# A one-layer vision tower: attention pipelined over four groups, expert weight splits moved later, slots filled from a table

**Profiler page.** The page is one execution under the profiler, slowest core; times in us unless marked ns, Lnnn a source line. Parts: engine busy times, 40 slices in busy tenths (PEclk is TensorE's granted clock), DMA queues, the critical chain, the costliest instruction groups (busy, mean ns, idle before and its releaser), DMA issues.

```text
span 382.6 us, 8404 instructions
## 1 busy us (share of the span) xinstructions
PE 319.6 (84%) x2770; PEld 251.4 (66%) x2771; DVE 212.2 (55%) x516; ACT 153.1 (40%) x361; POOL 77.3 (20%) x129
## 2 busy tenths in 40 slices
PE   4389677687777686999937999999999999999982
PEld 3378566576566466999924777777777777777750
DVE  0157788998999576776532444444444434444430
ACT  0113478887989423334412223233322323333220
POOL 5510010100110000057600113121121313122131
PEclk9879986986989688799967999999999999999995
DMA  7940066766674720038950121312222231322121
GB/s 258 390 166 2 1 195 200 208 215 183 191 231 130 231 73 4 0 96 271 287 109 27 27 43 27 55 27 41 41 41 41 29 53 27 42 41 41 15 21 22
DMA packets 27748, 39.25 MB, mean 103 GB/s; under 512 B 5969, under 2 KB 20177, under 8 KB 27601
## 3 DMA queue, kind: packets, MB, share of 16 engines
q1 hardware_dynamic: 19680, 25.42, 22.9%
q0 software_dynamic: 5456, 9.25, 11.9%
q10 hardware_dynamic: 2592, 4.33, 3.2%
HBM read 28.57 MB, written 10.42 MB: 102 GB/s over the span
## 4 chain that ended last, share of the span: by engine, by line
PE 56%; DVE 15%; DMA 9%; POOL 5%; issue 5%; ACT 5%; ACTq 1%; SPq 1%; POOLq 0%; DVEq 0%
PE bank L853 14%; PE bank L855 14%; PE bank L854 14%; PE bank L1072 5%; POOL slots_x L356 5%; DMA stage<-in_L_ffn_w 4%; DVE experts L221 3%; DMA hres<-in_pos 3%; PE bank L865 2%; DVE stats L547 2%; PE bank L1039 1%; ACT experts L217 1%; PE bank L939 1%; DVE hres L543 1%; DMA fw<-slots_x 1%
## 5 line engine op out<-in xcount | busy, mean ns | idle before, releaser
L853 PE MATMUL bank<-experts,fw 128*128 x350 | 104.7, 299 | 3.6 <-DVE fw L821 1.9
L855 PE MATMUL bank<-experts,fw 128*128 x350 | 104.5, 299 | 0.0
L854 PE MATMUL bank<-experts,fw 128*128 x350 | 104.5, 299 | 0.0
L366 POOL DMA_INDIRECT out<-fw,meta x25 | 38.8, 1553 | 149.1 <-DVE fw L812 149.1
L804 DVE SCALAR_TENSOR_TENSOR fw<-bank,fw 128x352 f32<-128x352 f32 x50 | 26.2, 524 | 50.7 <-ACT fw L516 50.7
L853 PEld LDWEIGHTS bank<-experts,fw 128*128 128x128 f16 x350 | 34.4, 98 | 20.9 <-issue 10.3
L516 ACT ACTIVATE fw<-bank 128x352 f32<-128x352 f32 x50 | 23.1, 463 | 61.5 <-PE bank L855 61.5
L855 PEld LDWEIGHTS bank<-experts,fw 128*128 128x128 f16 x350 | 34.5, 99 | 12.4
L854 PEld LDWEIGHTS bank<-experts,fw 128*128 128x128 f16 x350 | 34.5, 98 | 11.2
L521 ACT ACTIVATE fw<-bank 128x512 f16<-128x512 f32 x25 | 14.9, 597 | 57.8 <-PE bank L1072 57.8
L865 PE MATMUL bank<-experts 128*128 128x256 f32 x108 | 28.6, 423 | 5.6 <-DMA experts<-in_w_proj 5.6
(11 more groups left out here) (161 smaller groups left out, 531.1 us busy)
## 6 DMA issues: line engine op xcount, KB each, us to landing
stage<-in_L_ffn_w SPq DMA_DIRECT2D x24, 352.0 KB, 4.0
experts<-in_patches SPq DMA_DIRECT2D x9, 384.0 KB, 10.7
fw<-slots_x SPq DMA_DIRECT2D x25, 128.0 KB, 2.0
slots_x<-xh POOLq DMA_DIRECT2D x8, 397.5 KB, 5.0
stage<-in_L_ffn_w SPq DMA_DIRECT2D x8, 384.0 KB, 3.3
xh<-in_L_ffn_w SPq DMA_DIRECT2D x6, 352.0 KB
xh<-in_L_ffn_w SPq DMA_DIRECT2D x6, 256.0 KB
hres<-in_pos ACTq DMA_DIRECT2D x3, 384.0 KB, 12.1
```

Of the source, the lines that this page charges most:

```text
L366: pool.indirect_dma_start(acc, bass.IndirectOffsetOnAxis(meta[:, b, E:E + 1].bitcast(I32), 0), ysb[:, b % 2, :], None, compute_op=ALU.add) ...
L853: t.matmul(psum, stat(0), lo, start=first, stop=False)
L854: t.matmul(psum, stat(0), hi, start=False, stop=False)
L855: return t.matmul(psum, stat(1), hi, start=False, stop=last)
```

**Starting point.**

| | us |
|---|---|
| median of 3 runs | 383.28 (383.09 to 383.35) |
| the profiled execution | 384.38 |
| its span, first to last instruction | 382.6 |

**Computes.**

```python
q = proj(Wq) * d ** (-0.5)            # 16 heads of 16; each image attends to itself
s = jnp.einsum('bhqd,bhkd->bhqk', q, k)
attn = 1.0 + s + 0.5 * s * s          # no exponential
attn = jnp.where(causal, attn, 0.0)
o = jnp.einsum('bhqk,bhkd->bhqd', attn, v)
z = jnp.sum(attn, axis=-1, keepdims=True) + EPS
y = (o / z).transpose(0, 2, 1, 3).reshape(b, t, dim) @ Wo.T
...
scores = jax.nn.softmax(xt @ gate_w.T, axis=-1)
topk_w, topk_i = jax.lax.top_k(scores, K)       # K = 2 of E = 8 experts
for e in range(E):
    y = y + comb[:, e:e + 1] * _swiglu(xt, w1[e], w2[e], w3[e])   # 256 -> 704 -> 256
y = y + _swiglu(x, sw1, sw2, sw3)               # shared expert, 256 -> 384 -> 256
```

**Change tried.** It has these parts.

- **Front.** The positions move from ScalarE's queue to SyncE's, each behind patches 1, 4 and 7. Only three attention matrices are split, one tile earlier. The first three expert chunks are split behind tiles 6 to 8. The first projection no longer waits for the turning of tile 8.
- **Attention, four groups in flight.** q and k are written once, in float32, by ScalarE (`qk_ev`); the scores are 8 float32 products, one on each of four row groups in turn, instead of 24 float16 ones. v goes to VectorE. The small constant of the sum comes from a 109th row in v and in the scores, so one operation of `o_norm` goes. The output is kept in float32 and copied once, by VectorE (`oT_ev`). TensorE's order in group g is scores(g), turn_o(g-3), project(g+1), by_query(g-2), values(g-1). The hardware loops go. Only five chunks are split in the attention.
- **Second layer norm.** The output projection is float32 with unsplit weights. Tiles 0 to 3 are projected between the steps of the last groups. Each normed tile is written to DRAM by GpSimd (`x2d`).
- **Weight splits.** Of 48 chunks 3 are split in the front, 5 in the attention, 19 in shared tiles 2 to 8 (2, 3, 3, 3, 3, 3, 2), and 21 in blocks 0 to 6, three in each. The third staging buffer lies over the last three normed tiles, so chunk 8 is loaded only when these are written out.
- **Slot table.** Instead of 18 scatters, VectorE builds a table (`tabulate`), TensorE sums it with 18 float32 products (`slot_table`), and VectorE reads off each slot's row and weight. The part of `tabulate` left out below forms, for each half of the 18 choices, two products of 9 x 25 elements. GpSimd gathers the rows of a block straight from `x2d`, four blocks ahead. The cleared slots, the scatters, `meta` and SyncE's loads of blocks go.
- **Blocks.** TensorE's list is unrolled. A block b under 8 waits until the chunks of expert b are split.

```diff
+CHUNKS = E * 6
+IN_FRONT = 3
+IN_ATTENTION = 8
+IN_SHARED = (0, 0, 2, 3, 3, 3, 3, 3, 2)
+IN_BLOCK = 3
+AHEAD = 4
...
+        def load_chunk(sp, i):
+            if i >= 3:
+                sp.wait_ge(s("w_lo"), i - 2)
...
+            for i in range(IN_ATTENTION, CHUNKS):
+                if i == IN_ATTENTION:
+                    sp.wait_ge(s("x2_out"), 16 * TILES)
+                    sp.wait_ge(s("x2_f"), TILES)
+                load_chunk(sp, i)
...
         @block.gpsimd
...
+            for T in range(TILES):
+                pool.wait_ge(s("xh2_s"), T + 1)
+                pool.dma_start(x2d[tokens(T), :], xh2[:, T, :]).then_inc(s("x2_out"), 16)
...
+            pool.wait_ge(s("row_s"), 1)
+            for b in range(AHEAD):
+                gather(b)
...
             for b in range(BLOCKS):
...
+                if b + AHEAD < BLOCKS:
+                    pool.wait_ge(s("bx_tr"), b + 1)
+                    gather(b + AHEAD)
...
         @block.scalar
...
+            for g in range(GROUPS):
+                squares(g, g % 2)
+                if g < GROUPS - 1:
+                    qk_ev(g + 1, (g + 1) % 2)
+                if g >= 1:
                     o_evict(g - 1)
+                if g % 2 == 1 and IN_FRONT + g // 2 < IN_ATTENTION:
+                    chunk_hi(act, IN_FRONT + g // 2)
...
+            for b in range(E - 1):
+                silu(b)
+                bx_hi(b + 1)
+                for i in chunks_in("block", b)[:-1]:
+                    chunk_hi(act, i)
+                h_hi(b)
+                chunk_hi(act, chunks_in("block", b)[-1])
...
         @block.vector
...
+            for g in range(GROUPS):
+                if g >= 1:
+                    v_ev(g, g % 2)
+                if g % 2 == 0 and g >= 2 and IN_FRONT + g // 2 - 1 < IN_ATTENTION:
+                    chunk_lo(dve, IN_FRONT + g // 2 - 1)
+                masked(g, g % 2, 0)
+                if g >= 3:
+                    oT_ev(g - 3, GT)
+                for r in range(1, 4):
+                    masked(g, g % 2, r)
+                if g >= 2:
+                    o_norm(g - 2, g % 2)
...
+            def tabulate():
+                J = 2 * TILES
+                dve.wait_ge(s("ramp_s"), 1)
+                step(v.scalar_tensor_tensor(gate_b, slotf.unsqueeze(2).to_broadcast([P, J, BLOCKS + 1]), 1 / P,
+                                            bidx[:, :].unsqueeze(1).to_broadcast([P, J, BLOCKS + 1]), ALU.mult, ALU.is_ge))
+                step(v.tensor_reduce(blks, gate_b[:, :, 1:], AX.X, ALU.add))
+                step(v.scalar_tensor_tensor(place, blks, -float(P), slotf, ALU.mult, ALU.add))
+                step(v.tensor_tensor(gate_b[:, :, 0:BLOCKS], gate_b[:, :, 0:BLOCKS], gate_b[:, :, 1:], ALU.subtract))
...
+                for j in range(J):
+                    v.tensor_scalar(hot_p[:, j, :], places, place[:, j:j + 1], None, ALU.is_equal).then_inc(s("hot_s"), 1)
...
             choose_experts()
             g_mul(0)
-            slot_weights()
             count_tokens()
+            place_tokens()
+            tabulate()
             shared_tile(0)
-            place_tokens()
+            blocks_experts()
             shared_tile(1)
-            blocks_experts()
+            rows_of_slots()
             for T in range(2, TILES):
                 shared_tile(T)
+                for i in chunks_in("shared", T):
+                    chunk_lo(dve, i)
             bx_lo(0)
...
+            for b in range(E - 1):
                 mul(b)
                 bx_lo(b + 1)
+                chunk_lo(dve, chunks_in("block", b)[0])
                 if b:
+                    y_ev(b - 1, (b - 1) % 2, 16 * (b - 2) if b > 2 else None)
+                chunk_lo(dve, chunks_in("block", b)[1])
                 h_lo(b)
+                chunk_lo(dve, chunks_in("block", b)[2])
...
         @block.tensor
...
+                for c in range(DC):
+                    for r in range(4):
+                        rows = slice(32 * r, 32 * r + 32)
+                        ins = t.matmul(bank[2 + r][0:GT, 2 * c * GT:2 * (c + 1) * GT], qk[rows, a, 4 + c, :],
+                                       qk[rows, a, c:c + 3:2, :], start=True, stop=True)
...
             def up(b):
                 e = expert_of(b)
+                if b < E:
+                    pe.wait_ge(s("w_lo"), 6 * b + 6)
                 pe.wait_ge(s("bx_lo"), b + 1)
```

More of the change, by code:

```diff
@@ L124, in vit_moe @@
         rz = sb("rz", [P, 2, HEADS])
-        zz = sb("zz", [P, 2, HEADS])
         small = [0]
@@ L197, in staged @@
-        def staged(c, late):
-            return (stage[:, 0], stage[:, 1], stage_late if late else stage_early)[c % 3]
-        def is_late(e):
-            return isinstance(e, int) and e >= 6
-        def load_chunk(eng, c, late, pieces, split):
-            if split is not None:
-                eng.wait_ge(s("w_lo"), split)
-            for parts, k, lo, hi, src in pieces:
-                eng.dma_start(staged(c, late)[0:parts, lo:hi].rearrange("p (k n) -> p k n", k=k),
-                              src).then_inc(s(f"stage_in{c % 3}"), 16)
@@ L211, in load_expert_chunk @@
[L211 to L221 removed]
+                (P, 2, 0, 2 * D, w2[e:e + 1, 3 * P:5 * P, :].rearrange("e (k p) n -> p (e k) n", p=P)),
@@ L230, in expert_lo @@
-        def expert_lo(dve, e, c):
-            off, size, _ = expert_chunk(e, c)
-            split_lo(dve, expert_at(e, 1, off, size), expert_at(e, 0, off, size), size, c, is_late(e),
-                     e * 6 + c)
+        def load_chunk(sp, i):
+            if i >= 3:
+                sp.wait_ge(s("w_lo"), i - 2)
+            for parts, k, lo, hi, src in expert_chunk(i)[2]:
+                sp.dma_start(staged(i)[0:parts, lo:hi].rearrange("p (k n) -> p k n", k=k),
+                             src).then_inc(s(f"stage_in{i % 3}"), 16)
@@ L235, in tokens, with chunks_in @@
+        def chunks_in(part, n):
+            first = IN_ATTENTION + sum(IN_SHARED[:n]) if part == "shared" else CHUNKS - IN_BLOCK * (E - 1 - n)
+            return range(first, first + (IN_SHARED[n] if part == "shared" else IN_BLOCK))
+        assert IN_ATTENTION + sum(IN_SHARED) == CHUNKS - IN_BLOCK * (E - 1)
         def tokens(T):
@@ L990, in logits @@
                 for k in range(DC):
-                    ins = t.matmul(bank[4][:, T * E:(T + 1) * E], x2T[:, T, k, :], gateT[:, k, :],
+                    ins = t.matmul(bank[6][:, T * E:(T + 1) * E], x2T[:, T, k, :], gateT[:, k, :],
                                    start=(k == 0), stop=(k == DC - 1))
                 ins.then_inc(s("lg_mm"), 1)
-            for T in range(4):
-                oproj(T)
-            for T in range(TILES):
+            oproj(0)
+            turn_o(GROUPS - 3, 0)
+            pe.wait_ge(s("v_ev"), GROUPS)
+            oproj(1)
+            by_query(GROUPS - 2)
+            values(GROUPS - 1, 0)
+            oproj(2)
+            turn_o(GROUPS - 2, 1)
+            x2t(0)
+            by_query(GROUPS - 1)
+            oproj(3)
+            turn_o(GROUPS - 1, 0)
+            for T in range(1, TILES):
                 if T >= 2:
```

521 lines of the change are left out of this document (209 added, 312 removed).

**Effect.** Change in run time: -5.1%.

The changed kernel took 365.2 us as the median of 4 runs (361.94 to 367.65), against 383.31 for the kernel before (383.09 to 385.82). The ratio is 0.9485, with a 95% interval of 0.9397 to 0.9573. The forecast was 364.3, in a range of 352 to 380. The profiled execution took 363.95 us, its span was 361.1 against 382.6, and the mean granted clock of TensorE 0.956 against 0.911. Ratios leave out the executions in a slower state that some kernels have, and as the profiled execution of the experiments with four buffers and with 13 early chunks was one of these, only their stages are compared, not their spans.

The account below looks back on a forecast made before the run. Attention was held by VectorE, ScalarE and handoffs, routing by the chain over 18 scatters, blocks by TensorE. Terms through the second norm -32.8, shared stage +11.0, blocks +2.8 sum to -19.0: predicted 364.3 us, range 352 to 380.

Parts of the forecast that it names:

- What bounds the old attention: Old attention stage: held by VectorE, ScalarE and handoffs, 7.8 us per group; a third of both engines' work is weight splits.
- Front: Start to first scores: -2.1 - 2.9 + 2.3 - 1.1 = -3.8 us, first scores at 46.4 instead of 50.18.
- Period of the attention: Attention groups: TensorE longest by a little at 4.6 us, with 0.9 for the clock 5.1; bounds 4.5 to 7.5.
- Behind the last scores: Second layer norm: first residual 4.6 us after group 10's scores, at 102.0; 17.1 more to the last normed tile.
- `tabulate`: Routing, VectorE building the slot table: 9.0 us, to 172.8 in the old trace's time; chunk 8 split at 179.5.
- Round of a buffer: Shared stage: 18 chunks in six rounds of three buffers, 5.35 us each; block 0 at 213.2 against 202.24, +11.0.
- Blocks: Expert blocks: up(7) waits once for chunk 47, +2.8 us; no cost of gathers or unrolling; bounds 0 and +6.
- Rival 1: Shared stage: the round of buffers is no limit, block 0 at 203, -29; time 354; chance 0.15.
- Rival 2: Attention gains less, still faster: period 6.1 to 6.8 us, +10 to +17, time 374 to 381; chance 0.19.
- rival 3: Attention: TensorE stays at its lower level, 7.5 us per group; slower than before, time 388; chance 0.11.
- Rival 4: Shared-stage splits hidden at no cost and attention at its limit of 4.5; time 348; chance 0.03.

Follow-up runs that it names:

- the first and the last experiments: First: changed kernel with up(b) waiting only for w1 and w3 chunks, 358.54 us. Last: four buffers, finer waits, rows and bias first, spread table, 13 early chunks, 343.7 us.

**Why the forecast came out.**

The sum was 2.5 us off in the span (-19.0 forecast, -21.5 found). Its terms were off by more, with signs that cancel, and that they cancel is luck.

1. **What bounds the old attention.** Splits and handoffs, as said. The old kernel without the splits shows the share: 1.1 to 1.8 of 2.9 us per group are the splits. The period that the prediction compared with, 7.8, was too long by 0.4, which its sum did not use. But with three per group the price is another one: the waits for chunks, in order, ahead of the squares. The prediction saw 3.7 us of such waits in the earlier trace rows and used only the busy times. Had the change moved splits in rather than out, this step would have failed by 2.4 us and more per group, as the expectation for 33 chunks did.
2. **Front.** 44.55 instead of 46.4, 1.9 us better. The first residual came at 13.55, 2.3 us sooner than before, of which 2.1 was forecast; the rest is in the splits and the projection's place, which no run parted, and in part variation: the same code ahead of the first scores gave 43.6 to 45.2 in other executions.
3. **Period of the attention: the term that missed most.** 4.50 against 5.1. TensorE's group is what the prediction worked out at full clock (4.6, bound 4.5); the clock of 0.9 that it allowed for was wrong, as the granted clock was 1.00 over the whole stretch, with TensorE 94% busy, where it had been 0.82 with TensorE 73% busy. The product that had been in doubt took 1.00 us, the value taken: four row groups side by side in float32. The Trainium skill, "TensorE: Matmul & The Clock Gate", section "Why this matters for your kernels", has four products of 32 rows in distinct row groups at 3.07 times the speed of one after another; by that the scores would cost 0.94 us, by the pairs of the old scores 1.3, and the trace with its 1.00 is nearer to the page.
4. **Behind the last scores: missed the other way.** The first residual came 7.4 us behind them, not 4.6, as 1.9 us of TensorE's wait for the norm are followed by values of 1.54 us and a projection of 2.08, mostly at the lower clock level (0.59 granted from 92.78 to 96.98); the prediction had counted only ScalarE and VectorE here. And to the last normed tile 18.8 us instead of 17.1. The two take back 4.5 of the 7.9 us that front and period had given beyond the forecast.
5. **`tabulate`.** 7.0 us, not 9.0: 18 comparisons took 3.61, or 0.20 each, where 0.29 had been read from operations with two inputs. What stood between it and the first late split was 7.9 us (134.0 to 141.9) against 6.7 (172.8 to 179.5) forecast, with products at half speed.
6. **Round of a buffer.** The mechanism was right: the round carries the stage (chain of waits), ScalarE waits for chunks, VectorE's low parts come in threes. Its size was 5.66, not 5.35: landings on the chain of 5.06, 2.54 and 3.19 us, 3.5 in the median, plus waits for shared operations in order, which the 0.25 for handoffs did not hold. The fourth buffer settles that it is the buffer: 28.4 us for the same eighteen chunks. Up(0) stood at 177.4; the forecast has 180.4 in the new trace's time, 3.0 later, because the stage began 3.3 us sooner.
7. **Blocks.** One stall, before up(7), as forecast; 3.05 us against 2.8, and gone with the finer wait. No cost of gathers, of the unrolled list or of three splits per block. The remaining 0.3 of +3.4 is 1.0 us more from up(0) to the second turning (14.2 against 13.3) and 0.6 less behind the last one.

Rival 1 (the round is no limit) falls by the chain and by the fourth buffer. Rival 2 (attention gains less) and 3 (TensorE at its lower level, 7.5 us per group) fall by the period of 4.50 at a clock of 1.00. No run showed rival 3's mechanism. With 33 chunks the period is 8.79 at a clock of 0.77, and that kernel is slower than the old one, but TensorE is busy only 65% there: it stands behind waits for chunks in every group; what the lower clock adds to them was not parted. Rival 4 was half true: the attention is at its limit of 4.5, the shared stage is not free.

**What to carry to other kernels.**

A split, copy or cast that waits for a transfer in an engine's fixed order costs the wait of everything behind it, not its own time; place it where the engine has room and the data has long landed, and take the rate at which buffers go round (load, first reader, last reader) as a price of its own. When one engine becomes the bound, ask what its gaps had cost in clock and take that away with them. And let each wait ask only for what its reader reads: one wait parted in two was worth 3 us here, and taking the next stage's first rows out from behind the last splits another 4.

**What the runs showed of the hardware.**

- **The clock behind a short gap differed between executions of the same code.** The 18 products of the table took 4.22, 4.53 or 6.33 us in three kernels that are the same up to there, behind waits of 0.92, 0.92 and 1.45 us. This moves the first late split from 24.1 to 28.5 us behind the logits. The same is seen behind the stall of up(7). Six us from the end of the stall, in the changed kernel and then in the one with the spread table:

```profile
228.70:234.70 6.00, 6.00 (x45) 4.24 (x45) 1.38 (x3) 1.20 (x3) 0.69 (x1) 1.00 0.22 41
```

```profile
223.78:229.78 6.00, 6.00 (x31) 3.60 (x32) 0.53 (x1) 0.94 (x3) 0.70 (x1) 0.72 0.23 42
```

  The wait itself was 2.88 and 2.83 us. At a clock of 1.00 (of 1.2 and 2.4 GHz the upper) it cost 3.05 us in all, at 0.72 it cost 4.74. The changed kernel's four runs spread over 5.7 us. The old kernel's spread over 2.7 beside them, but over 6.7 and 8.0 in eleven runs each beside the first and the last experiments, so the spread is not the changed kernel's alone; what share of it these levels have was not shown.
- Four float32 products of 32 rows, each on its own row group, run side by side: eight of 216 columns (16 records) took 1.00 us, as the 24 float16 ones in pairs had. One after another they would take some 3.3 us, an estimate from the six records of 256 columns on the whole array that take 1.46.
- Three buffers of 352 or 384 KB with a landing of 3.5 us in the median gave one chunk per 1.9 us, four one per 1.6 us (28.4 / 18), with a landing that grew by only 0.2 us.
